# One stage for a graph layer's attention, the sums of its gathered rows and its convolution's weight preparation

### Which function is being tuned?

```python
# layer 1: x1 is the output of layer 0
xn = batchnorm(x1, norm1_g, norm1_b)
agg = segment_sum(xn[src], dst, N) / max(deg, 1)          # the gathered rows and their sums
conv_out = relu(agg @ W_conv + b_conv)
# performer attention; the queries, keys and values of a short sequence of rows of x1
q, k, v = (heads(h_dense, W) for W in (Wq, Wk, Wv))
qf, kf = phi(q, True), phi(k, False) * mask                # exp(u - diag - max) / sqrt(M) + KEPS
attn = (qf @ (kf.T @ v)) * z @ Wo
y = conv_out + attn[batch, pos] + x1                       # then batchnorm(y, norm2_g, norm2_b)
# layer 2, for each of 8 heads h
Wx = x @ Ws[h] + Wb[h]
s = Wx[dst] @ a_w[h, :d] + Wx[src] @ a_w[h, d:] + a_b[h]
```

### Which lines change?

Attention and the sums become one stage. On TensorE and ScalarE attention's work is a generator: each tile of the sums is followed by one turn of it, and pauses are turns in which it does nothing. VectorE does attention's steps, and ScalarE now copies the sums' banks out. The sums have two banks (four before), six gather slots (four before), and take their indices straight from the list. The convolution's weights are loaded first in this stage and scaled, split and multiplied by the shift there; the convolution itself starts with its tiles. The head weights' halves are made by GpSimd between gathers from tile 12 on; the products with the attention vectors and their reductions are made by VectorE behind attention, and no longer by GpSimd and by the heads' stage.

```diff
+    def fill_in_turns(self, pool, loads=1):
         pool.wait_ge(self.landed, 16 * loads)
         for k in range(self.blocks):
             self.nc.gpsimd.tensor_copy(self.hi[0][:, k, :], self.w_in[:, k, :]).then_inc(self.hi_made, 1)
+            yield
         for k in range(self.blocks):
             pool.wait_ge(self.hi_made, k + 1)
             self.nc.gpsimd.tensor_tensor(self.lo[0][:, k, :], self.w_in[:, k, :], self.hi[0][:, k, :], ALU.subtract)\
                 .then_inc(self.made, 1)
+            yield
...
+    def reduce_part(self, dve, n):
+        k, j = n // 2, n % 2
+        at = slice(j * HEADS, (j + 1) * HEADS)
+        dve.wait_ge(self.part_made, n + 1)
+        self.nc.vector.tensor_reduce(self.wa[:, k, at] if k < KC else self.bias_uv[:, at],
+                                     self.part[j][:, :].rearrange("p (h d) -> p h d", h=HEADS),
+                                     mybir.AxisListType.X, ALU.add).then_inc(self.reduced, 1)
+    def reduce(self, dve):
+        nc, (bias_uv, wa, wa_both) = self.nc, (self.bias_uv, self.wa, self.wa_both)
+        dve.wait_ge(self.halves.landed, 16 * (2 * HEADS + 4))
         for k in range(KC + 1):
             for j, a in enumerate(self.a):
                 source = self.halves.w_in[:, k, :] if k < KC else self.bias[:, :]
-                self.nc.gpsimd.tensor_tensor(self.parts[:, k, j, :], source, a[:, :], ALU.mult).then_inc(self.made, 1)
-def attention(nc, c, x1, Wq, Wk, Wv, Wo, proj, first_rows, other_rows, head_weights, head_sources):
+                wait(dve, self.reduced, 2 * k + j - 1)
+                nc.vector.tensor_tensor(self.part[j][:, :], source, a[:, :], ALU.mult).then_inc(self.part_made, 1)
+                if k or j:
+                    self.reduce_part(dve, 2 * k + j - 1)
+        self.reduce_part(dve, 2 * KC + 1)
+        dve.wait_ge(self.reduced, 2 * (KC + 1))
+        nc.vector.tensor_tensor(bias_uv[:, HEADS:], bias_uv[:, HEADS:], self.ab[:, :], ALU.add)
+        nc.vector.tensor_copy(wa_both[:, :, 0:2 * HEADS], wa[:, :, :]).then_inc(self.wa_hi_made, 1)
+        dve.wait_ge(self.wa_hi_made, 1)
+        nc.vector.tensor_tensor(wa_both[:, :, 2 * HEADS:], wa[:, :, :], wa_both[:, :, 0:2 * HEADS], ALU.subtract)
...
+    def root(self, act, c):
+        act.wait_ge(self.moments, KC)
+        self.nc.scalar.activation(self.tmp[:, :], self.mom[:, :, 1], ACT.Ln, bias=c["eps"][:, 0:1]).then_inc(self.step, 1)
+        act.wait_ge(self.step, 1)
+        self.nc.scalar.activation(self.tmp[:, :], self.tmp[:, :], ACT.Exp, scale=-0.5).then_inc(self.step, 1)
+    def prepare(self, dve, c):
+        nc, gb, mom, scale, shift, step = self.nc, self.gb, self.mom, self.scale, self.shift, self.step
+        for k in range(KC):
+            nc.vector.bn_aggr(mom[:, k, :], self.stats[:, k, :, :].rearrange("p t f -> p (t f)"))\
+                .then_inc(self.moments, 1)
+        dve.wait_ge(self.landed, 64)
+        dve.wait_ge(step, 2)
+        nc.vector.tensor_tensor(scale[:, :], self.tmp[:, :], gb[:, 0, :], ALU.mult).then_inc(step, 1)
+        dve.wait_ge(step, 3)
+        nc.vector.tensor_tensor(shift[:, :], mom[:, :, 0], scale[:, :], ALU.mult).then_inc(step, 1)
+        dve.wait_ge(step, 4)
+        nc.vector.tensor_tensor(shift[:, :], gb[:, 1, :], shift[:, :], ALU.subtract).then_inc(step, 1)
+        dve.wait_ge(step, 5)
+        for k in range(KC):
+            ins = nc.vector.tensor_scalar(self.shift_all[:, k, :], c["ones"][:, :], shift[:, k:k + 1], None, ALU.mult)
+        ins.then_inc(self.params, 1)
+        for k in range(KC):
+            nc.vector.tensor_scalar(self.hi[0][:, k, :], self.w[:, k, :], scale[:, k:k + 1], None, ALU.mult)\
+                .then_inc(self.hi_made, 1)
+        for k in range(KC):
+            dve.wait_ge(self.hi_made, k + 1)
+            nc.vector.scalar_tensor_tensor(self.lo[0][:, k, :], self.w[:, k, :], scale[:, k:k + 1],
+                                           self.hi[0][:, k, :], ALU.mult, ALU.subtract)
+    def shift_product(self, pe):
+        pe.wait_ge(self.params, 1)
+        for k in range(KC):
+            ins = self.nc.tensor.matmul(self.p_shift[:, :], self.shift_all[:, k, :], self.w[:, k, :],
+                                        start=k == 0, stop=k == KC - 1)
+            if k == KC - 1:
+                ins.then_inc(self.shifted_w, 1)
+            yield
+    def keep_shift(self, dve):
+        dve.wait_ge(self.shifted_w, 1)
+        self.nc.vector.tensor_copy(self.shift_w[:, :], self.p_shift[:, :])
...
+FILL_FROM, EXP_AT = 12, (31, 9)
+def pause(turns):
+    for _ in range(turns):
+        yield
...
+    with Stage(nc, "sums1") as st:
+        U = 6
+        msg = st.slots(st.sb, "msg", U, [P, D])
+        same, res = st.slots(st.sb, "same", 4, [P, P]), st.slots(st.sb, "res", 4, [P, D])
+        p_sum = st.slots(st.ps, "p_sum", 2)
+        zeros = st.sb("zeros", [P, D])
+        same_made, added_up, evacuated = st.sem("same_made"), st.sem("added_up"), st.sem("evacuated")
+        zeroed, zero_row = st.sem("zeroed"), st.sem("zero_row")
+        gathered, stored = st.slots(st.dma_sem, "gathered", U), st.slots(st.sem, "stored", 4)
...
+                conv_weights.load(sp, *conv_sources)
                 sp.dma_start(xt[:, :], x1[0:T, :]).then_inc(loaded, 16)
                 load_weights(sp, loaded, [(w[n][:, :, :], m) for n, m in enumerate((Wq, Wk, Wv, Wo))])
                 sp.dma_start(pr[:, :, :], proj.rearrange("(c p) d -> p c d", p=P)).then_inc(loaded, 16)
+                sp.wait_ge(zeroed, 1)
+                sp.dma_start(sums[ZROW:, :], zeros[:, :]).then_inc(zero_row, 16)
                 head_weights.load(sp, *head_sources)
+                for t in range(NET):
+                    sp.wait_ge(evacuated, t + 1)
+                    sp.dma_start(rows(sums, t), res[t % 4][:, :]).then_inc(stored[t % 4], 16)
+                sp.wait_ge(zero_row, 16)
+                for s in range(4):
+                    sp.wait_ge(stored[s], 16 * len(range(s, NET, 4)))
             @block.gpsimd
             def _(pool):
-                head_weights.fill(pool)
-            @block.tensor
-            def _(pe):
+                nc.gpsimd.memset(zeros[:, :], 0.0).then_inc(zeroed, 1)
+                fill = head_weights.fill_in_turns(pool)
+                for t in range(NET):
+                    wait(pool, added_up, t - U + 1)
+                    nc.gpsimd.indirect_dma_start(out=msg[t % U][:, :], in_=x1[:, :], out_offset=None,
+                                                 in_offset=bass.IndirectOffsetOnAxis(ap=c["src_list"][:, t:t + 1], axis=0))\
+                        .then_inc(gathered[t % U], 16)
+                    if t >= FILL_FROM:
+                        next(fill, None)
+            def attend_on_pe(pe):
+                yield from pause(3)
+                yield from conv_weights.shift_product(pe)
...
+                        if n == 2 and k == KC - 1:
+                            ins.then_inc(s["projected"], 1)
+                        yield
+                yield from pause(2)
                 pe.wait_ge(s["qkv_made"], 3)
...
+            @block.tensor
+            def _(pe):
+                attend = attend_on_pe(pe)
+                for t in range(NET):
+                    pe.wait_ge(same_made, t + 1)
+                    pe.wait_ge(gathered[t % U], 16 * (t // U + 1))
+                    wait(pe, evacuated, t - 1)
+                    nc.tensor.matmul(p_sum[t % 2][:, :], same[t % 4][:, :], msg[t % U][:, :], start=True, stop=True)\
+                        .then_inc(added_up, 1)
+                    next(attend, None)
+                for _ in attend:
+                    pass
             @block.vector
             def _(dve):
+                conv_weights.prepare(dve, c)
+                conv_weights.keep_shift(dve)
...
+                head_weights.reduce(dve)
+            def attend_on_act(act):
+                conv_weights.root(act, c)
                 for n in range(2):
+                    yield from pause(EXP_AT[n])
                     act.wait_ge(s["bias_made"], n + 1)
                     for h in range(HEADS):
                         nc.scalar.activation(feat[:, n, h, :], bank[h // 2][0:T, (h % 2) * M:(h % 2 + 1) * M], ACT.Exp,
                                              bias=bias[:, n, h:h + 1]).then_inc(s["exp_made"], 1)
-def conv_nodes(nc, c, x1, sums, W, b, g1, b1, stats1, first_rows, other_rows, y, stats2):
+                        if h % 3 == 2:
+                            yield
+            @block.scalar
+            def _(act):
+                attend = attend_on_act(act)
+                for t in range(NET + 1):
+                    if t < NET:
+                        wait(act, added_up, t - 3)
+                        nc.scalar.copy(same[t % 4][:, :], c["same"][:, t, :]).then_inc(same_made, 1)
+                    if t > 0:
+                        act.wait_ge(added_up, t)
+                        wait(act, stored[(t - 1) % 4], 16 * ((t - 1) // 4))
```

(130 more changed lines are left out.)

49 lines of the change are left out of this document (27 added, 22 removed).

### What does the profiler show before the change?

One profiled execution on the slowest core, in us unless ns is written; L12 is line 12 of the kernel. 1 busy time (PEld: TensorE's weight loads), 2 busy tenths in 40 slices (PEclk: granted clock), 3 DMA queues, 4 the chain that ended last, 5 costly groups with the idle time before them and its releaser, 6 DMA issues. The chain is left out here.

```text
span 4102.4 us, 64458 instructions
## 1 busy us (share of the span) xinstructions
PE 3341.2 (81%) x15056; PEld 2428.5 (59%) x15056; DVE 2705.9 (66%) x5963; ACT 1262.8 (31%) x2956; POOL 2202.9 (54%) x2770
## 2 busy tenths in 40 slices
PE   6999999769998899997564997899400659976799
PEld 4888888635555677776211886788300127741677
DVE  5333333269998699999233998888313658843798
ACT  0111111148887566665010111222100112211222
POOL 1111111286663699998253775666584667755332
PEclk9999999879999999999587999899755879988999
DMA  3333333444443444443285675688300879978798
GB/s 115 117 116 116 116 117 116 136 140 140 141 142 108 145 143 143 142 143 96 71 262 181 204 218 182 210 257 257 94 6 10 258 236 308 307 241 265 255 298 266
DMA packets 380028, 699.30 MB, mean 170 GB/s; under 512 B 88890, under 2 KB 91497, under 8 KB 379818
## 3 DMA queue, kind: packets, MB, share of 16 engines
q1 hardware_dynamic: 313658, 506.57, 37.7%
q0 software_dynamic: 66288, 191.78, 16.6%
HBM read 403.31 MB, written 294.76 MB: 170 GB/s over the span
## 5 line engine op out<-in xcount | busy, mean ns | idle before, releaser
L943 PE MATMUL sums_p_sum<-sums_msg,sums_same 128*128 128x512 f32 x474 | 315.5, 773 | 171.1 <-DMA sums_msg<-x,sums_idx 65.4
L236 PE MATMUL sort_p_out<-sort_w_lo,sort_xT_hi 128*128 128x512 f32 x948 | 370.7, 391 | 0.0
L236 PE MATMUL sort_p_out<-sort_w_hi,sort_xT_hi 128*128 128x512 f32 x948 | 370.5, 391 | 0.0
L430 DVE TENSOR_TENSOR sort_res<-sort_p_out,sort_bias 128x512 f32<-128x512 f32 x158 | 109.3, 692 | 390.1 <-PE sort_p_out L236 390.1
L943 PEld LDWEIGHTS sums_p_sum<-sums_msg,sums_same 128*128 128x128 f32 x474 | 87.8, 224 | 397.9 <-issue 247.6
L533 POOL CAST sort_pos_i<-sort_rank 125x1 int32 (+1 forms) x80 | 16.9, 212 | 570.3 <-DVE sort_rank L419 513.5
L918 DVE COPY sums_res<-sums_p_sum 128x512 f32<-128x512 f32 x237 | 163.4, 689 | 223.6 <-PE sums_p_sum L943 223.2
L236 PE MATMUL sort_p_out<-sort_w_hi,sort_xT_lo 128*128 128x512 f32 x948 | 271.6, 408 | 0.0
L236 PEld LDWEIGHTS sort_p_out<-sort_w_lo,sort_xT_hi 128*128 128x128 f32 x948 | 178.1, 188 | 40.5
L908 ACT CAST sums_same<-all_same 128x128 f32 (+1 forms) x237 | 69.7, 297 | 428.3 <-PE sums_p_sum L943 388.0
L236 PEld LDWEIGHTS sort_p_out<-sort_w_hi,sort_xT_hi 128*128 128x128 f32 x948 | 177.9, 188 | 39.7
(11 more groups left out here) (440 smaller groups left out, 10450.5 us busy)
## 6 DMA issues: line engine op xcount, KB each, us to landing
sums<-sums_res SPq DMA_DIRECT2D x237, 256.0 KB, 4.1
from_src<-sort_res SPq DMA_DIRECT2D x79, 256.0 KB, 2.0
from_dst<-sort_res SPq DMA_DIRECT2D x79, 256.0 KB, 2.6
from_x<-sort_res SPq DMA_DIRECT2D x79, 256.0 KB, 2.0
sums<-messages_res SPq DMA_DIRECT2D x79, 256.0 KB, 2.0
update_fx<-from_x SPq DMA_DIRECT2D x79, 256.0 KB, 2.6
x<-update_res SPq DMA_DIRECT2D x79, 256.0 KB, 4.1
conv_xt<-x SPq DMA_DIRECT2D x79, 256.0 KB, 3.1
```

The costliest lines, as they stand in the source:

```text
L236: ins = nc.tensor.matmul(out, x_half[:, i, :], w_half[:, j, :], start=n == 0, stop=n == len(products) - 1)
L430: nc.vector.tensor_tensor(res[n][s % 2][:, :], p_out[n][:, :], bias[n][:, :], ALU.add)\
L943: nc.tensor.matmul(p_sum[s][:, :], same[s][:, :], msg[s][:, :], start=True, stop=True)\
```

### How fast was the old version?

| | before |
|---|---|
| median of 3 runs | 4104.45 us |
| profiled execution | 4104.09 us |
| its span in the trace | 4102.4 us |
| TensorE busy, matmuls | 3341.2 us (81%) |
| VectorE busy | 2705.9 us (66%) |
| GpSimd busy | 2202.9 us (54%) |
| ScalarE busy | 1262.8 us (31%) |
| mean granted TensorE clock | 0.908 |
| DMA, mean over the span | 170 GB/s |

### Did it help?

Run time went down by 2.7%.

| | before | changed |
|---|---|---|
| median | 4106.18 us (4 runs, 4102.44 to 4109.20) | 3995.10 us (4 runs, 3983.55 to 3998.16) |
| profiled execution | 4104.09 us | 3983.55 us |
| its span in the trace | 4102.4 us | 3981.8 us |
| mean granted TensorE clock | 0.908 | 0.919 |

The ratio is 0.9725, with a 95% interval of 0.9703 to 0.9746: 111 us less, where 99 us were forecast; the time lies in the range of 3978 to 4034 us. The profiled execution is the lowest of the four.

A forecast was written before the change was run, and what follows sets the result against it. The prediction took the sums as bound by transfers (DMA 0.86 busy at 267 GB/s) and attention as a chain of hand-offs. Savings of 93 - 28 + 12 - 7 = 70 us, plus 25 and 4, made 99 us: 4005 us, between 3978 and 4034 us.

The forecast's parts named there:

- Attention off the path: Attention's own stage between the nodes' update and the sums: gathers start at 1953 us, so all 93 us leave the path.
- Six gather slots raising the DMA share from 0.86 towards 0.95: In the sums: six gather slots instead of four keep the DMA engines busier, giving back some 12 us of 160.
- What comes back in the merged stage: Merged stage: 28 us of traffic for attention's and the convolution's loads, plus 7 us of in-order stalls of TensorE and ScalarE.
- Behind the sums: Convolution no longer prepares weights (23 us) or waits for their load (about 2 us); heads' reductions leave, counted as 4 us.
- The way to a slower kernel: Merged stage: attention's 93 us stay and ScalarE's copies stretch tiles from 2.0 to 2.6 us; 4122 us, chance of slower 0.03.

### Why was the prediction right, and which terms were off?

The main cause of the measured 111 us is the merged stage, which is 85 us shorter in the traces. Attention's 93 us left the path and 47 us of them came back in the sums, which leaves 46 us; and the sums by themselves became 39 us faster. Another 30 us are preparation that the convolution and the heads no longer do.

- Attention off the path, 93 us forecast: right. The first gather started 95.3 us after the update's last statistics' end (1953.2 to 2048.5 us) and starts 2.3 us after it now.
- Six gather slots raising the DMA share from 0.86 towards 0.95, which gives back some 12 us: mis-sized, this step failed. With attention left in its own stage, straight code with direct indices took the sums from 158.1 to 144.0 us, and six slots instead of four to 118.8 us: 39 us, and the kernel from 4111.33 to 4064.83 us. The slots alone gave 25 us. The forecast read the sums as bound by transfers, because the DMA engines were 0.86 busy. They were held back by what was in flight, some 2.3 gathers at a time before and 3.7 with six slots, estimated from their landing times: with the same 79 gathers and stores the engines came from 0.83 busy and 261 GB/s over all of the sums to 0.98 and 345 GB/s. Both rose, while the forecast let only the share rise; and even by the shares, 0.86 to 0.95, its 160 us would have become 145 us, 15 us less and not 12. It also gave no price to the index copy ahead of each gather and to the loop, which are the other 14 us: the copy waited for an earlier gather's landing, 21.9 us in all, so that no more than three gathers were in flight in four slots. TensorE's clock rose along, from 0.84 to 0.93; its part in the 39 us stays open.
- What comes back in the merged stage, 28 us for the bytes of attention's and the convolution's loads and 7 us for stalls of TensorE and ScalarE: also mis-sized, the other way. The sums took 118.8 us alone and 166.1 us in the merged stage, 47 us more. Without attention's computation they took 154.2 us, so it costs them 12 us, not 7. Without its loads as well they took 138.4 us, so 4.4 MB cost 16 us in these traces (the medians of the kernels divide the sum of the two otherwise, 17 and 10 us). The other 20 us are what the convolution's and the heads' loads, the start and what else of the hole remains cost together; they were not tried apart. More than half of the 47 us falls due early in the stage, most of it in one hole. From the first gather to the fifth copy out of a bank it is 39.3 us, against 11.2 us when the six-slot sums ran alone, 28 us more; the tiles behind take 126.8 us against 107.6 us, 19 us more. The sums' first store is issued behind 36 us of loads on the same queue, ScalarE's fifth copy, which needs the first store's buffer, waits 25.4 us for it, and TensorE waits 22.8 us for ScalarE. The forecast priced the bytes of these loads and not their place ahead of the stores. The Trainium skill, "DMA: Bandwidth & Descriptors", section "Issuing engines are not separate DMA queues", says that transfers run on the same 16 DMA engines whichever engine starts them. The trace agrees: the 12 gathers that GpSimd started beside SyncE's loads took 7.2 us to land (median), against 5.4 us for the 67 behind the hole. In the hole the engines are 0.88 busy at 279 GB/s, and one gather is started in its 23 us.
- Behind the sums, 25 us in the convolution and 4 us in the heads: right, 26.8 and 3.3 us.
- The way to a slower kernel, all of attention's hand-offs stalling TensorE and ScalarE's copies stretching a tile to 2.6 us: it did not come about. All of attention's computation costs the sums 12 us, and ScalarE's copies with two banks ran 79 tiles in 120.0 us when attention came first, 1.5 us a tile.

With the measured terms the sum is 93 - 47 + 39 = 85 us, and 85 + 27 + 3 = 115 us in the traces, less the 2.5 us by which the update ended later in the trace after; the medians say 111 us. The 85 us come out by the way the terms are taken; what bears them out is the run with attention put ahead of the sums, by which overlap is worth 43 us where the terms give 46 us. That the forecast of 99 us came near is in part luck: its two wrong terms stood against each other, 27 us too little for the sums and 12 us too little for the return.

A first theory after the result, that the stage's gain was overlap alone, was wrong too: with attention run ahead of the new sums the kernel took 4037.93 us, 43 us more than the changed kernel, so 43 us of the 111 are overlap.

### What carries over to other kernels?

A DMA share of 0.86 is not yet a bound: where a gather waits for a slot that TensorE frees, two more slots can be worth tens of us by themselves (25 us here, beside 43 us for moving attention into the stage), and they can be tried alone first. When a change merges stages and also rewrites one of them, price the rewritten part by itself. Where loads and stores share a queue, look for a store that is issued tens of us after its data was ready.

### What did the runs show of the hardware?

With the same transfers, the DMA engines' busy share and the bytes per busy time rose together, from the loop with four slots over straight code with four to straight code with six: 261 GB/s at 0.83, 288 at 0.86, 345 at 0.98, that is 314, 335 and 352 GB/s per full share. So the share by itself understated what was left. The Trainium skill, "DMA: Bandwidth & Descriptors", section "Bandwidth", gives 341 GB/s for one transfer of 1 MB and advises transfers of that size; here 256 KB each way reached 345 GB/s over 119 us, with up to six gathers in flight and stores beside them.

Some loads took SyncE longer to issue with gathers beside them. The four weight matrices and the projection of attention took 13.2 us of issue in the merged stage, the projection's 64 KB alone 5.21 us; in the kernel before, where no gather ran then, they took 5.1 us and 2.08 us. The eight loads of 128 KB for the heads took 12.94 us in the merged stage and 11.14 us before, so most of their issue time is not owed to the gathers. A store of 256 KB took 0.32 us to issue.
